# All eight products of x and the first weight set among the count groups of a graph and expert network

**Profile.** How to read it: one execution, slowest core, us unless ns; L and a number is a source line. 1 busy time by engine, 2 the same in 40 slices (tenths; PEclk the granted TensorE clock), 3 DMA queues, 4 the chain that set the end, 5 groups by cost and what they waited for, 6 DMA issues and landing times.

```text
span 163.1 us, 2344 instructions; the slowest of 8 cores (144.2 to 163.1 us)
## 1 busy us (share of the span) xinstructions
PE 149.2 (91%) x941; PEld 80.7 (49%) x941; DVE 54.8 (34%) x158; ACT 36.4 (22%) x79; POOL 56.6 (35%) x84
## 2 busy tenths in 40 slices
PE   0799899899999999999999798889999999899990
PEld 0577666445695645754543454476634333533320
DVE  2799990518239502102011101560403601000303
ACT  5959690110241102012000201000041420100000
POOL 6939887271797474466740000110100000000000
PEclk9999999998888888888888888888888888888888
DMA  5799999988885877878830899999999991000000
GB/s 72 209 308 376 301 314 339 323 236 263 143 214 128 250 185 243 274 217 276 252 129 0 263 247 305 339 323 317 341 341 333 352 376 72 0 0 0 4 4 20
DMA packets 7200, 35.45 MB, mean 217 GB/s; under 512 B 1161, under 2 KB 1682, under 8 KB 4626
## 3 DMA queue, kind: packets, MB, share of 16 engines
q1 hardware_dynamic: 4178, 23.36, 46.4%
q0 software_dynamic: 2720, 11.80, 23.8%
q10 hardware_dynamic: 288, 0.10, 0.3%
HBM read 35.20 MB, written 0.07 MB: 216 GB/s over the span
## 4 chain that ended last, share of the span: by engine, by line
PE 78%; issue 8%; DVE 5%; POOL 4%; ACT 2%; DMA 1%; DVEq 0%; POOLq 0%
PE bank L1066 11%; PE bank L1276 11%; PE bank L1329 10%; PE bank L959 8%; PE bank L1085 7%; PE bank L975 4%; PE bank L1166 4%; PE bank L983 3%; PE bank L1061 3%; PE bank L1031 2%; PE bank L1189 2%; POOL block L404 2%; POOL rstd L397 2%; DVE block L652 1%; PE bank L1047 1%
## 5 line engine op out<-in xcount | busy, mean ns | idle before, releaser
L418 POOL DMA_INDIRECT block<-in_experts,w_rows x22 | 21.1, 960 | 12.9 <-DMA block<-in_experts,w_rows 8.2
L959 PE MATMUL bank<-block 128*128 128x256 f16 x128 | 18.0, 300 | 5.6 <-DVE block L652 5.6
L959 PEld LDWEIGHTS bank<-block 128*128 128x128 f16 x128 | 13.2, 106 | 11.0 <-issue 7.1
L1066 PE MATMUL bank<-zT,block 128*64 128x256 f32 x128 | 18.4, 442 | 0.0
L397 POOL TENSOR_TENSOR rstd<-var_eps,minus_half 128x1 f32<-128x1 f32 x7 | 4.6, 662 | 37.0 <-DVE var_eps L636 26.8
L652 DVE TENSOR_TENSOR block<-edges_h,nodes 128x2048 f16<-128x2048 f16 x13 | 15.2, 1218 | 0.1
L983 PE MATMUL bank<-nodes 128*128 128x256 f16 x94 | 14.1, 300 | 0.0
L1066 PEld LDWEIGHTS bank<-zT,block 128*64 128x64 f32 x128 | 9.7, 155 | 7.6 <-issue 2.5
L1329 PE MATMUL bank<-block,zT 128*64 128x512 f32 x48 | 12.8, 701 | 0.7 <-ACT zT L606 0.7
L983 PEld LDWEIGHTS bank<-nodes 128*128 128x128 f16 x94 | 9.8, 108 | 5.8 <-issue 4.4
L404 POOL DMA_INDIRECT block<-in_w,w_rows x8 | 10.6, 1321 | 4.7 <-ACT w_rows L517 2.7
(11 more groups left out here) (237 smaller groups left out, 182.1 us busy)
## 6 DMA issues: line engine op xcount, KB each, us to landing
block<-in_late SPq DMA_DIRECT2D x12, 1024.0 KB, 19.5
slab<-in_late SPq DMA_DIRECT2D x5, 1024.0 KB, 21.5
slab<-in_gcn_w SPq DMA_DIRECT2D x1, 1024.0 KB, 10.1
slab<-in_sage_r SPq DMA_DIRECT2D x1, 1024.0 KB, 13.4
slab<-in_sage_l SPq DMA_DIRECT2D x1, 1024.0 KB, 18.2
shared_w<-in_shared SPq DMA_DIRECT2D x1, 768.0 KB, 11.0
x<-in_x SPq DMA_DIRECT2D x1, 512.0 KB, 6.6
block<-in_experts,w_rows POOLq DMA_INDIRECT x22, 4.8
```

Of the source, the lines that this page charges most:

```text
L418: nc.gpsimd.indirect_dma_start(out=pair_w(p)[:, e * EXPERT_W:(e + 1) * EXPERT_W], out_offset=None, in_=experts_in, in_offset=bass.Indirect ...
L959: last = nc.tensor.matmul(cnt[t][:, 0:TOKENS], columns[:, j, t * P:(t + 1) * P], columns[:, HOT_COLS + j, :], start=start and j == 0, stop ...
L1066: last = nc.tensor.matmul(pair_ps[q][e * INTER:(e + 1) * INTER, k * TOKENS:(k + 1) * TOKENS], w[:, k, c, e], zT[:, c, :], start=c == 0, st ...
```

**Timings so far.**

| | us |
|---|---|
| median of three runs | 166.11 |
| lowest and highest | 165.35, 166.27 |
| the profiled execution's own time | 165.12 |
| its span (core 0, the slowest) | 163.1 |
| cores of die 0, median span and mean granted TensorE clock | 162.8, 0.852 |
| cores of die 1, median span and mean granted TensorE clock | 145.1, 0.998 |
| TensorE matmul busy (core 0) | 149.2 (91%) |
| VectorE, ScalarE, GpSimd busy (core 0) | 54.8, 36.4, 56.6 |

**Reference program.**

```python
def _L0_gnn_ref(x, edge_index, weight, bias):
    n = x.shape[0]
    adj = jnp.zeros((n, n), dtype=x.dtype)
    adj = adj.at[edge_index[0], edge_index[1]].set(1.0)
    adj = adj.at[edge_index[1], edge_index[0]].set(1.0)
    adj = adj + jnp.eye(n, dtype=x.dtype)
    deg = jnp.sum(adj, axis=1)
    dinv = 1.0 / jnp.sqrt(deg)
    adj = adj * dinv[:, None] * dinv[None, :]
    return adj @ (x @ weight) + bias
...
x = x + _L0_gnn_ref(_layernorm(x, axis=-1), edge_index, L0_gnn_weight, L0_gnn_bias)
x = x + _L0_ffn_ref(_layernorm(x, axis=-1)[None], ...)[0]
x = x + _L1_gnn_ref(_layernorm(x, axis=-1), edge_index, ...)
x = x + _L1_ffn_ref(_layernorm(x, axis=-1)[None], ...)[0]
```

**Patch.** Only the order of TensorE's program changes; every product is still made, into the same banks. One `xw` is set behind the ScalarE group ahead of group 8, one behind each of groups 8, 9, 11 and two behind group 10, one behind the ScalarE group ahead of group 12, and the eighth behind group 12, which is the last one. The loop behind the transposes of `linked` then finds none left.

```diff
                 if group in ACT_PLACES:
                     n = ACT_PLACES.index(group)
                     pe.wait_ge(act_hot_ready, n + 1)
                     count_group(hot_act[n], act_hot_used)
+                    if n:
+                        xw(dense)
+                        dense += 1
                 pe.wait_ge(hot_ready, group + 1)
                 count_group(hot[group % HOT_BUFS], hot_used, start=group == 0, stop=group == DVE_GROUPS - 1)
-                if 8 <= group < DVE_GROUPS - 1:
+                if group >= 8:
+                    xw(dense)
+                    dense += 1
+                if group == 10:
                     xw(dense)
                     dense += 1
```

**Effect.** Run time went down by 8.1%.

| | before | after |
|---|---|---|
| median of ten executions each, us | 165.2 (164.79 to 166.27) | 151.93 (151.48 to 154.13) |
| ratio | | 0.9195, 95% interval 0.9159 to 0.9231 |
| profiled execution, us | 165.12 | 153.59 |
| its spans, cores 0 to 3 | 163.1, 162.5, 162.4, 163.1 | 148.2, 148.3, 146.5, 148.2 |
| its spans, cores 4 to 7 | 144.9, 145.5, 145.3, 144.2 | 149.5, 151.6, 148.3, 149.8 |

The change is 8% faster, against a forecast of slower. Every execution of before took 164.79 us or more, and its profile shows why, one die at a lower clock. Of 13 executions of after, two (171.33 and 173.41 us) had cores at 0.82 to 0.87; they and the profiled one are not among the ten. In the first of the two only cores 2 and 3 of die 0 were at 0.824, cores 0 and 1 at 0.96; in the other it was all of die 1.

A forecast was written before the change was run, and what follows sets the result against it. TensorE was taken as the bound from 18.93 us to the end of the counting. Terms +2.6, +0.25 and -0.7 gave +2.15 us, plus about 0.1 for die 0's lower clock: 168.3 us predicted, range 166.6 to 170.8.

The forecast's parts named there:

- the lower clock of die 0: From about 34 us on, die 0's lower clock would now cover the whole aggregation: +0.1 us or so.
- A product put between two groups fills no wait: Counting stretch: TensorE runs without a gap, so three products moved ahead of the last count cost 3 x 0.86 = +2.6 us.
- The four products cover 2.7 to 2.8 us of waiting: Behind the transposes: four products (3.49 us) hide the wait for degrees, inverse roots and u; only 0.7 us is exposed.
- The sum is +2.15 us: Start of the aggregation: +2.6 for three products, +0.25 for the fourth, -0.7 behind the transposes.
- Nothing gives that back: After the aggregation: a chain mostly of TensorE work, so the +2.15 us stays.
- The step that was named as a possible loss: Aggregation (4.04 us): a new 2.8 us idle stretch could bring the low clock back, losing up to as much again, about 172.
- The way named for the other side: Groups from 8 on still wait for one-hot blocks, moved products cost no time, only 0.7 us counts: 165.4 us; faster 0.08.

**Why the prediction was wrong.**

The forecast was 168.3 us, 2 us slower than before; the change was timed at 151.93 against 165.2, 8% faster.

**The main cause.** What was timed is the absence of a fall of the clock. In the profile of before, all four cores of die 0 went from a granted clock of 1.00 to 0.81 at 34 to 35 us and stayed there to the end, which made their spans 162.8 us where the other die, at 1.00, needed 145.1: 17.7 us of price. With the change 11 of 13 executions didn't have that fall. Put together, 165.2 - 17.7 + 2.2 for the later aggregation + 1.7 for the half clock in it is an estimate of 151.4 us, against 151.93 measured. The change as work is slower: when both were timed later on two chips where the kernel before doesn't fall at 34 us and takes 148.19 and 151.03 us, the change took 154.29 and 156.50 (1.041 and 1.036 by the medians; by the lowest executions 3.3 and 4.0 us).

**The step that failed.** The forecast took the low clock of die 0 as a fixed part of the chip: "the lower clock of die 0, which begins about 34 us, would now cover the whole aggregation, +0.1 or so". It was the largest term of all, 17.7 us, and it wasn't fixed. The profile of before had the sign: the same program at 0.852 and 162.8 us on one die and 0.998 and 145.1 on the other, the fall on four cores at once, in the middle of about 7.5 us of packed float32 matmuls which this change takes apart. A change that alters TensorE's load at that very place could have kept or lost those 17.7 us, and the range of 166.6 to 170.8 had no room for it.

The Trainium skill, TensorE: Matmul & The Clock Gate, section Seeing it yourself, describes a peak-current limiter that takes a whole die to 13/16 of the clock once three of its cores run dense matmuls. Die 0 of before agrees with it (0.81 on all four cores); die 1, whose cores ran the same program, doesn't (0.998 on the mean), and in the execution of 171.33 us two cores of a die had a mean of 0.824 and the other two of 0.96. The same section of the Trainium skill advises to budget the lower clock for sustained dense matmuls on all cores under the default power profile. Here the measurement differs: die 1 of before kept full clock, and with TensorE's pause filled by float16 work, die 0 of one chip ran at 1.00 up to about 119 us and was at 0.81 only from there to 135.

**The steps that held.** "A product put between two groups fills no wait and pushes the last group back by its whole length": on a core at full clock the products took 0.86 us each between groups of 0.87, with no wait of TensorE among them. "The four products cover 2.7 to 2.8 us of waiting": the pause that they left measured 2.87. "The sum is +2.15 us": the aggregation started at 35.59 in place of 33.30 us, +2.29, or +2.22 counted from the first count group of the stretch. "Nothing gives that back", said of what follows the aggregation: the spans of cores at full clock went from 144.4 to 146.6 us on one chip, and from 144.3 to 146.6 on another, with the pause filled.

**The step that was named as a possible loss.** The half clock behind a new idle stretch came on most cores: in three profiled executions of the change 16 of 24 cores show 0.50 in the aggregation, which then takes 5.1 to 6.7 us in place of 3.7. The forecast left it out of the likeliest case, and its figure for it, about 172 us, even lay outside its range; it is the likely case. Its size was too high: the forecast let the aggregation lose up to its own length of 4.04 us again, and it lost 1.4 to 3.1, mostly 1.7. With the pause filled by unused float16 matmuls no core of four profiled executions had it there, and the kernel took 150.90 us where the unfilled one took 154.29, and 154.18 where that took 156.50. Of these 3.4 and 2.3 us only 0.7 and 1.1 stand between the lowest executions. A pause of 2.78 us in the old order, ahead of the four products, cost 5.3 us (155.59 against 150.33). In the first timing's slowest core it was 1.7 us (5.37 in place of 3.67); a wait of 2.19 us for an expert's g ahead of 65.88, and a second dip of the clock behind it (down to 0.65 in the stretch 66 to 70 us), came on top.

**The way named for the other side didn't happen.** It was that the moved products would ride in waits for one-hot blocks, at 165.4 us. There were no such waits.

**What stays open.** By what the change escapes the fall isn't settled. Three explanations remain that were looked at: TensorE's pause, the taking apart of the 16 packed float32 matmuls, and the half clock, each of which could lower the load of four cores just where the fall began. A fourth was not: the half clock, which meets some cores and not others, puts the cores of a die out of step. One execution hints that timing matters: with the pause put into the old order, die 0 (spans 147.5 to 152.4 us) kept 1.00 where the three kernels with a filled or half-filled pause on that chip had 14 to 16 us at 0.81. Kernels that fill the pause with float16 or float32 work, or put the pause into the old order, would tell them apart only where the kernel before falls, and in 28 executions on four chips it never took more than 154.76 us. The two executions of the change that did fall have mean clocks of 0.824 and 0.827 on their slowest cores, under the 0.852 of before, so the fall came earlier there than at 34 us or several us at 0.50 were added to it; no trace of them was kept. That the change and not the circumstances of the first timing made the difference there rests on its ten executions of before, which by their times (164.79 us and more) all fell, against two of thirteen of the change; it is likely, and not shown by an experiment.

**What to carry to other kernels.**

When a profile shows one die at a lower clock than the other, take that as a term of its own: price it by the spans of the two dies, ask whether the change touches TensorE's load where the fall begins, and forecast two cases, with the fall and without it. Do the sum of waits on the undisturbed die; here it was good to about 0.1 us, and it is the least that the change costs where there is no fall. Independent work that covers a wait is worth as much as the wait: moved ahead of it, three products of 2.6 us became 2.6 us of delay, and the pause they left cost most cores another 1.7 us of clock. A filling of unused matmuls avoided that loss of clock, and took 0.7 and 1.1 us off the lowest times on two chips.

**What the runs showed of the hardware.**

The same kernel took 165.2, 150.33, 148.19, 147.88 and 151.03 us on five occasions, at least four of them on different chips. The highest and the lowest are 17.3 us apart, against about 2.2 us that the later aggregation costs.

A pause of TensorE of 2.87 us was followed by a stretch at 0.50 (1.2 GHz) on some cores and not on others in the same execution (6, 4 and 6 of 8). The low clock began between 34.9 and 36.9 us, on some cores still in the pause (up to 0.6 us before its end) and on others only in the aggregation behind it (up to 1.2 us in). A pause of 1.56 us was followed by no such stretch on any of eight cores.

The stretch at 0.81 need not last to the end. On one chip the cores of die 0 were at 0.81 from about 119 to 135 us and at 1.00 from 136 on, while in the kernel before on the chip of the first timing it lasted from 35 us to the end. The kernel with the pause filled with float16 work, core 0 of that chip (us, busy times, PEclk, DMA share, GB/s):

```profile
100.00:120.00 20.00, 19.27 (x142) 10.91 (x142) 7.54 (x32) 4.31 (x7) 0.55 (x1) 1.00 1.00 333
120.00:134.00 14.00, 13.31 (x81) 5.79 (x79) 0.98 (x2) 1.95 (x4) 0.00 (x0) 0.81 1.00 357
136.00:148.00 12.00, 9.63 (x46) 3.02 (x42) 2.81 (x8) 0.00 (x0) 0.00 (x0) 1.00 0.02 3
```

TensorE is about as busy in the stretch ahead, at 1.00, as in the one at 0.81. On the other die of the same execution the low level ended at 124 us, with TensorE and the DMA engines as busy behind it as in it; core 4:

```profile
122.00:124.00 2.00, 2.00 (x10) 0.66 (x8) 0.00 (x0) 0.82 (x2) 0.00 (x0) 0.81 1.00 356
124.00:126.00 2.00, 2.00 (x11) 0.51 (x9) 0.15 (x1) 0.00 (x0) 0.00 (x0) 0.99 1.04 360
126.00:128.00 2.00, 2.00 (x36) 1.83 (x36) 0.54 (x1) 0.27 (x1) 0.00 (x0) 1.00 0.98 324
```
